# A Perceiver layer on one core: small bias, mask and gate loads moved behind the first weights and context

## The chip, the cores and the metric

The kernel runs on one core of one Trainium2 chip. The metric is the device time of one execution in microseconds (us), as the median of several runs.

## The reference

One layer of a Perceiver on 4 sequences of 128 tokens with 512 features, in float32. Three blocks follow each other, each added to x: cross attention onto a context of 4 x 2048 rows (16 heads of 64), self attention (16 heads of 32), and a gated mixture of attention experts. Cut to what matters here:

```python
x = x + xattn(layernorm(x), ctx, ctx, Wq, bq, Wk, bk, Wv, bv, Wo, bo)
#   q = query @ Wq + bq; k = ctx @ Wk + bk; v = ctx @ Wv + bv
#   softmax(q k^T / 8) v, all heads side by side, @ Wo + bo
x = x + attn(layernorm(x), head_mask, qkv_w, qkv_b, fc_w, fc_b)
#   q, k, v = (x @ qkv_w^T + qkv_b) * head_mask per head
x = x + ffn(layernorm(x), sim_matrix, gates, q_proj, k_proj, v_proj, o_proj)
#   logits = l2norm(x) @ l2norm(sim_matrix) - sigmoid(gates)
```

The change concerns how the small vectors bq, bk, bv, bo (1024 or 512 values each), the head mask, the first two parts of qkv_b and the gates come into the core's memory (SBUF).

## The kernel before, in words

Each engine runs its own instruction list, written out by hand in one function per engine in `layer` (L916): `_(sp)` L1041 issues most transfers, `_(pool)` L1103, `_(pe)` L1153 (TensorE), `_(act)` L1321 (ScalarE) and `_(dve)` L1438 (VectorE). Semaphores order them. A class `Plan` lays down which step each product belongs to.

Float32 products are made of three passes over a high and a low part: a tile is cast to its high part by ScalarE, and VectorE or GpSimd (POOL) subtracts it from the source to get the low part. So nothing can enter TensorE before its transfer has landed, ScalarE has cast it and one of the other two has subtracted.

The head of the kernel (`G.first`, L141) makes the first half of the values of sequence 0 (items v0 to v15, one per chunk of 128 context rows, 12 matmuls each, L1185), the transposes of the normalised x (item x, L1276) and the eight query products (q0 to q7, L1287), which are stored to memory and read back later. Then come 64 rounds of key products (L1209), scores (L1226), softmax and weighing (L1261), with the later values and output products between them, and then the self attention and the experts.

The transfers of the head, in the order in which SP issues them (L1069 to L1087): four parts of Wv (`raw_v`, 256 KB each), context chunk 0 (256 KB), x (4 x 256 KB), context chunks 1 to 3 (256 KB each), a 1024 KB block with chunks 4 to 7, Wq (4 x 512 KB), two parts of Wk, two 1024 KB blocks with chunks 8 to 15, and then bkT (L1082) and bvT (L1083). These two are loaded element by element: 1024 values of 4 bytes, each to a place of its own. Only then SP waits for the low parts of the first weights (`pre_lo`, L1084), issues half of Wo (L1085), and goes on to the queries and the staged weights.

POOL issues at its very start bqT (L1104, 1024 values element by element) and bo_b (L1105, one row of 2 KB spread to 128 partitions, 256 KB in all), makes the identity and a tile of ones, and then issues in `pool_begin` (L365) the head mask, two element-wise parts of qkv_b (512 values each) and the gates (16 values to 128 partitions). Its next work is the low part of context chunks 1, 3, 5 and so on (L1112), and the stores of the queries (L1128). After them it waits for bo_b and adds it to x (L1133).

Who reads the small tiles: ScalarE waits for bq at L1361, ahead of the whole first list, and VectorE at L1492; bq itself is used at L1381, as bias of a query's eviction. bk is first used by ScalarE at L1391, behind the wait of L1386, bv by VectorE at L1574 (wait at L1577). x with bo added is needed at L1570. The gates are read at L586, the mask and qkv_b's parts at L750, both in the last quarter of the kernel.

Of the kernel before, what the change touches and what calls it, by code (L numbers as in the profile page):

```python
# [915 lines left out]
def layer(nc, Z, M, x, ctx, Wq, bq, Wk, bk, Wv, bv, Wo, bo, q_s, self_w, qkv_b, fc_b, head_maskT, gates,  # L916
# [14 lines left out]
    with ExitStack() as stack:  # L931
# [108 lines left out]
        @block.sync  # L1040
        def _(sp):  # L1041
            def load(item):
                n = G.staged.index(item)
                if n >= STAGE_SLOTS:
                    part_free(sp, G.staged[n - STAGE_SLOTS])
                slot = G.slot[item]
                src = Wk[item[1] % NP] if item[0] == "wk" else Wv[item[1] % 2, :, item[2] * BANK:(item[2] + 1) * BANK]
                sp.dma_start(M.stage[:, slot], src).then_inc(filled[slot], 16)

            def load_chunk(b, n):  # L1050
                if b > 0:
                    sp.wait_ge(k_psum, STEPS * b - SB + n // SB + 1)
                    sp.wait_ge(v_psum, NC * (2 * b - 1) + n + SB)
                if b == 0 and n < SB:
                    src = ctx[0, 0].rearrange("p (c t) -> p c t", c=C)[:, :, n * P:(n + 1) * P]
                    sp.dma_start(chunk_of(ctx_raw, n), src).then_inc(chunk_in[n], 16)
                elif n % SB == 0:
                    src = (ctx[b, n // SB] if b < NB else self_w[n // SB]).rearrange("p (c t) -> p c t", c=C)
                    sp.dma_start(ctx_raw[:, :, n * P:n * P + BANK], src).then_inc(block_in[n // SB], 16)

            def load_q(i):
                b, j = divmod(i, NP)
                if b == 0:
                    sp.wait_ge(q_stored[j % QBUFS], 16 * (j // QBUFS + 1))
                if i >= 2:
                    sp.wait_ge(s_psum, 2 * SB * (i - 1))
                sp.dma_start(q[:, i % 2], q_s[j, :, b * P:(b + 1) * P]).then_inc(q_in[i % 2], 16)

            for c in range(C):  # L1069
                sp.dma_start(raw[c], Wv[0, :, c * BANK:(c + 1) * BANK]).then_inc(pre_in[c], 16)  # L1070
            load_chunk(0, 0)
            for b in range(NB):
                sp.dma_start(xs[:, b], x[b]).then_inc(x_in[b], 16)
            for n in range(1, 5):
                load_chunk(0, n)
            for c in range(C):
                sp.dma_start(wq[:, c], Wq[:, c]).then_inc(wq_in, 16)
            for i in range(2):
                sp.dma_start(raw[C + i], Wk[i]).then_inc(pre_in[C + i], 16)
            for n in range(8, NC, SB):  # L1080
                load_chunk(0, n)
            sp.dma_start(bkT[:], bk.rearrange("(j p) -> p j", p=P), allow_slow_non_contiguous=True).then_inc(bias_in, 16)  # L1082
            sp.dma_start(bvT[:], bv.rearrange("(j p) -> p j", p=P), allow_slow_non_contiguous=True).then_inc(bias_in, 16)  # L1083
            sp.wait_ge(pre_lo, len(PRE))  # L1084
            sp.dma_start(wo[:], Wo[:, :HALF]).then_inc(wo_in, 16)  # L1085
            for i in range(2):
                load_q(i)  # L1087
            for item in G.loads:
                if item[0] == "q":
                    load_q(item[1])  # L1090
                elif item[0] == "ctx":
                    load_chunk(*item[1:])
                elif item[0] == "wo":
                    k = item[1]
                    sp.wait_ge(o_psum, outs_of(k - 1)[-1] + 1)
                    sp.dma_start(wo[:], Wo[:, k % 2 * HALF:(k % 2 + 1) * HALF]).then_inc(wo_in, 16)
                else:
                    load(item)

            tail.sync(sp, X, projections, fc_b, qkv_b, out)  # L1100

        @block.gpsimd
        def _(pool):  # L1103
            pool.dma_start(bqT[:], bq.rearrange("(j p) -> p j", p=P), allow_slow_non_contiguous=True).then_inc(bq_in, 16)  # L1104
            pool.dma_start(bo_b[:], bo.rearrange("(a d) -> a d", a=1).broadcast_to([P, D])).then_inc(bo_in, 16)  # L1105
            make_identity(nc, pool, ident, id_ready)
            nc.gpsimd.memset(ones[:], 1.0).then_inc(ones_ready, 1)
            tail.pool_begin(pool, head_maskT, qkv_b, gates)

            def chunk_rest(b, n):  # L1110
                pool.wait_ge(chi_done, NC * b + n + 1)
                nc.gpsimd.tensor_tensor(chunk_of(ctxT[:, 1], n), chunk_of(ctx_raw, n), chunk_of(ctxT[:, 0], n).bitcast(F32), ALU.subtract).then_inc(clo_pool, 1)  # L1112

            def mask_rows(item):
                _, b, n = item
                if n == SCALED.start:
                    pool.wait_ge(tail.hm_in, 48)
                chunk_loaded(pool, b, n)
                rows = chunk_of(ctx_raw, n)
                nc.gpsimd.tensor_tensor(rows, rows, tail.hmT[:, :, None].broadcast_to([P, C, P]), ALU.mult).then_inc(scaled_done, 1)  # L1120

            chunk_rest(0, 1)
            chunk_rest(0, 3)
            for j in range(NP):
                if 2 * j + 5 < NC:
                    chunk_rest(0, 2 * j + 5)
                pool.wait_ge(q_done, j + 1)
                pool.dma_start(q_s[j], q_out[:, j % QBUFS]).then_inc(q_stored[j % QBUFS], 16)  # L1128

            pool.wait_ge(bo_in, 16)  # L1130
            pool.wait_ge(ln[5], NB)
            for b in range(NB):
                nc.gpsimd.tensor_tensor(xs[:, b], xs[:, b], bo_b[:], ALU.add).then_inc(xbo_done, 1)  # L1133
            for r in range(G.ROUNDS):
                for item in G.splits[2 * r] + G.splits[2 * r + 1] + G.late[r]:
                    if item[0] == "ctx":
                        if item[1] == NB and item[2] in SCALED:
                            mask_rows(item)
                        if item[2] not in LO_BY_DVE[item[1]]:
                            chunk_rest(item[1], item[2])  # L1140
                    else:
                        pool.wait_ge(whi_done, G.weight_count[item])
                        source, hi, lo = weight_parts(Z, M, item, M.stage[:, G.slot[item]])
                        nc.gpsimd.tensor_tensor(lo, source, hi.bitcast(F32), ALU.subtract).then_inc(wlo_done, 1)  # L1144
                for item in G.items(r):
                    tail.pool(pool, X, item, sim_matrix)
            for i in range(QBUFS):
                pool.wait_ge(q_stored[i], 16 * (NP // QBUFS))
            for item in G.rest:
                tail.pool(pool, X, item, sim_matrix)  # L1150
# [170 lines left out]
        def _(act):  # L1321
# [36 lines left out]
            act.wait_ge(ln[2], 1)  # L1358
            nc.scalar.activation(std[:], var[:], ACT.Sqrt).then_inc(ln[3], 1)
            split_hi(("ctx", 0, 3))  # L1360
            act.wait_ge(bq_in, 16)  # L1361
            for item in G.first:
                if item[0] == "x":
                    for b in range(NB):
                        act.wait_ge(xT_psum, b + 1)
                        nc.scalar.copy(xhi[:, :, b * P:(b + 1) * P], ps[:, QB + b].rearrange("p (c t) -> p c t", c=C)
                                       ).then_inc(xhi_done, 1)
                    for j in range(2):
                        query_weight(j)
                    for n in range(C, len(PRE)):  # L1370
                        pre_split(n)
                    for n in (6, 7):
                        split_hi(("ctx", 0, n))
                elif item[0] == "v" and item[2] + 4 < NC and item[2] not in (2, 3):
                    split_hi(("ctx", 0, item[2] + 4))
                elif item[0] == "q":
                    j = item[1]
                    act.wait_ge(q_psum, j + 1)
                    if j >= QBUFS:
                        act.wait_ge(q_stored[j % QBUFS], 16 * (j // QBUFS))  # L1380
                    nc.scalar.activation(q_out[:, j % QBUFS], ps[:, QB + j % 2, :TOK], ACT.Identity, bias=bqT[:, j:j + 1]  # L1381
                                         ).then_inc(q_done, 1)
                    if j + 2 < NP:
                        query_weight(j + 2)
# [53 lines left out]
        def _(dve):  # L1438
# [50 lines left out]
            for b in range(NB):  # L1489
                nc.vector.tensor_scalar(xn[:, b], xs[:, b], mv[:, b, 0:1], rstd[:, b:b + 1],  # L1490
                                        ALU.subtract, ALU.mult).then_inc(ln[5], 1)
            dve.wait_ge(bq_in, 16)  # L1492
            for item in G.first:
                if item[0] == "v":
                    value_out(item)
# [183 lines left out]
```

## Time and profile before

| what | value |
|---|---|
| median of 3 runs | 1373.46 us (1372.05 to 1374.89) |
| the profiled execution's own time | 1371.43 us |
| its span, first to last instruction | 1369.6 us |
| mean granted TensorE clock | 0.990 |
| busy: TensorE matmuls | 1320.4 us (96%) |
| busy: VectorE | 891.1 us (65%) |
| busy: ScalarE | 496.4 us (36%) |
| busy: POOL | 174.9 us (13%) |
| moved by DMA | 74.10 MB |

A busy engine is not necessarily the bound, and a share over the span says nothing about one stage: the first 30 us of this kernel are read apart from the rest below. Transfers issued by SP go through the queue that the profile names q1, those of POOL through q0.

### The profile page before, as it was taken

The numbers are of one execution on the slowest core, as the hardware profiler recorded it, in microseconds if no ns is written. First come the engines' busy times: TensorE is split into PE (matmuls) and PEld (weight loads), VectorE is DVE, ScalarE is ACT, GpSimd is POOL, SyncE is SP. The second block draws the span as 40 slices with busy tenths as digits, with TensorE's granted clock in tenths as the row PEclk, the third lists the DMA queues.
The fourth block names the chain that finished last, engine by engine and source line by source line (L and its number), as shares of the span: only waits on it lengthen the run. The fifth ranks groups of instructions, "written<-read, shape, count | busy, mean of one in ns | idle before, by whom it ended". The sixth has DMA issues, their size and how long they took to land.

```text
span 1369.6 us, 22355 instructions
## 1 busy us (share of the span) xinstructions
PE 1320.4 (96%) x9196; PEld 1091.7 (80%) x9196; DVE 891.1 (65%) x1280; ACT 496.4 (36%) x686; POOL 174.9 (13%) x140
## 2 busy tenths in 40 slices
PE   6999999989999999999999999999999988899999
PEld 5888888878878887788788878878787876788887
DVE  6528854695467458835764696457655557979779
ACT  4326522453145216513441363136213455421210
POOL 2211100230010003200100140011000500000030
PEclk9999999999999999999999999999999999899999
DMA  8201100230020005000200050010001321124300
GB/s 297 76 26 35 34 11 8 85 125 10 9 72 13 11 9 189 26 3 9 74 18 3 21 191 11 3 56 21 1 3 62 124 94 32 54 70 147 100 1 31
DMA packets 41731, 74.10 MB, mean 54 GB/s; under 512 B 5696, under 2 KB 11856, under 8 KB 40608
## 3 DMA queue, kind: packets, MB, share of 16 engines
q1 hardware_dynamic: 40720, 70.28, 15.5%
q0 software_dynamic: 912, 2.41, 0.5%
q8 instruction: 74, 1.21, 0.4%
q14 instruction: 25, 0.20, 0.0%
HBM read 69.53 MB, written 3.15 MB: 53 GB/s over the span
## 4 chain that ended last, share of the span: by engine, by line
PE 86%; DVE 11%; issue 2%; DMA 1%; ACT 0%; SPq 0%; DVEq 0%
PE b_ps L1185 26%; PE b_ps L1209 19%; PE b_ps L483 9%; PE b_ps L1226 9%; PE b_ps L1261 9%; PE b_ps L406 3%; PE b_ps L509 3%; DVE b_mx L1524 3%; PE b_ps L1195 2%; PE b_ps L1287 2%; PE b_ps L1241 1%; DVE b_prob L1542 1%; DVE b_ctxT L1441 1%; DVE b_mx L1531 1%; DVE b_mx L1529 1%
## 5 line engine op out<-in xcount | busy, mean ns | idle before, releaser
L1185 PE MATMUL b_ps<-wv,b_ctxT 128*128 128x512 f32 x1536 | 358.4, 393 | 11.1 <-DVE b_ctxT L1441 11.1
L1209 PE MATMUL b_ps<-b_ctxT,wk 128*128 128x512 f32 x1536 | 366.9, 394 | 1.2 <-DVE x L1466 1.2
L1185 PEld LDWEIGHTS b_ps<-wv,b_ctxT 128*128 128x128 f32 x1536 | 288.0, 189 | 74.3 <-issue 14.7
L1209 PEld LDWEIGHTS b_ps<-b_ctxT,wk 128*128 128x128 f32 x1536 | 285.8, 188 | 68.4 <-issue 8.3
L1391 ACT ACTIVATE b_kst<-b_ps,b_bkT 128x512 f32<-128x512 f32 x128 | 87.9, 687 | 508.2 <-PE b_ps L1209 508.0
L1458 DVE COPY b_V<-b_ps 128x512 f32<-128x512 f32 x128 | 88.3, 691 | 218.1 <-PE b_ps L1185 218.1
L1542 DVE TENSOR_TENSOR b_prob<-b_prob,b_ps 128x2048 f32<-128x2048 f32 x64 | 143.5, 2283 | 57.6 <-PE b_ps L1241 57.6
L1261 PE MATMUL b_ps<-b_prob,b_V 128*64 128x128 f32 x2048 | 139.7, 279 | 0.2 <-issue 0.2
L1408 ACT ACTIVATE b_prob<-b_prob 128x2048 f32<-128x2048 f32 x64 | 122.4, 1914 | 42.7 <-DVE b_prob L1542 42.7
L1402 ACT COPY b_prob<-b_ps 128x1024 f32<-128x1024 f32 x128 | 124.2, 1015 | 35.7 <-PE b_ps L1226 35.6
L1226 PEld LDWEIGHTS b_ps<-b_q,b_kst 64*128 64x128 f32 x2048 | 120.3, 187 | 20.3 <-issue 18.1
L1226 PE MATMUL b_ps<-b_q,b_kst 64*128 64x128 f32 x2048 | 133.8, 279 | 2.3 <-ACT b_kst L1391 1.5
L1261 PEld LDWEIGHTS b_ps<-b_prob,b_V 128*64 128x64 f32 x2048 | 116.4, 139 | 8.1 <-issue 0.9
L1144 POOL TENSOR_TENSOR wk<-stage,wk 128x512 fp32r<-128x512 f32 x30 | 39.8, 1327 | 623.4 <-ACT wk L1340 623.4
L1551 DVE TENSOR_TENSOR b_sm<-b_prob,b_sm 128x1024 f32<-128x1024 f32 x60 | 76.2, 1270 | 41.8 <-ACT b_prob L1408 37.9
L483 PE MATMUL b_ps<-b_ctxT,t_hhi 128*128 128x512 f32 x384 | 97.7, 392 | 0.0
L1524 DVE TENSOR_TENSOR b_mx<-b_ps,b_mx 128x1024 f32<-128x1024 f32 x64 | 78.1, 1220 | 8.8 <-ACT b_prob L1402 5.5
L483 PEld LDWEIGHTS b_ps<-b_ctxT,t_hhi 128*128 128x128 f32 x384 | 71.3, 188 | 14.7 <-issue 0.2
L1112 POOL TENSOR_TENSOR b_ctxT<-b_ctx_raw,b_ctxT 128x512 fp32r<-128x512 f32 x45 | 62.1, 1393 | 109.5 <-ACT b_ctxT L1331 109.4
L604 ACT CAST b_ctxT<-t_raw 128x2048 fp32r<-128x2048 f32 x16 | 30.7, 1917 | 86.8 <-PE b_ps L483 69.9
L1144 POOL TENSOR_TENSOR wv<-stage,wv 128x512 fp32r<-128x512 f32 x28 | 39.2, 1401 | 153.2 <-ACT wv L1340 153.2
L483 PE MATMUL b_ps<-b_ctxT,t_hlo 128*128 128x512 f32 x192 | 51.4, 389 | 0.0
(206 smaller groups left out, 1197.7 us busy)
## 6 DMA issues: line engine op xcount, KB each, us to landing
b_ctx_raw<-in_ctx SPq DMA_DIRECT2D x15, 1024.0 KB, 6.7
b_wo<-in_Wo SPq DMA_DIRECT2D x8, 1024.0 KB, 4.9
stage<-in_Wk SPq DMA_DIRECT2D x30, 256.0 KB, 2.8
stage<-in_Wv SPq DMA_DIRECT2D x28, 256.0 KB, 3.0
b_ctx_raw<-in_self_w SPq DMA_DIRECT2D x4, 1024.0 KB, 5.4
t_raw<-in_q_proj SPq DMA_DIRECT2D x16, 256.0 KB, 4.4
t_raw<-in_k_proj SPq DMA_DIRECT2D x16, 256.0 KB, 3.3
t_raw<-in_v_proj SPq DMA_DIRECT2D x16, 256.0 KB, 3.7
```

Of the source, the lines that this page charges most:

```text
L483: mm = nc.tensor.matmul(ps, hh[:, b, c], ww[:, c], start=i == 0, stop=i == len(terms) - 1)
L1144: nc.gpsimd.tensor_tensor(lo, source, hi.bitcast(F32), ALU.subtract).then_inc(wlo_done, 1)
L1185: mm = nc.tensor.matmul(ps[:, G.bank[item]], ctxT[:, a, k, n * P:(n + 1) * P], wv[:, w, k], start=m == 0, stop=m == len(terms) - 1)
L1209: mm = nc.tensor.matmul(ps[:, G.bank["k", t]], wk[:, i % 2, w, k], ctxT[:, a, k, s * BANK:(s + 1) * BANK], start=m == 0, stop=m == len(ter ...
L1226: mm = nc.tensor.matmul(ps[:, SCB + 2 * (t % 2) + h, c * P:(c + 1) * P], kst[rows, t % 2, c * P:(c + 1) * P], q[rows, i % 2], start=True, ...
L1261: mm = nc.tensor.matmul(ps[rows, OB, 0:P], V[:, c, col:col + HD], weights, start=c == 0, stop=c == NC - 1)
L1391: nc.scalar.activation(kst[:, t % 2], ps[:, G.bank["k", t]], ACT.Identity, bias=bkT[:, t // SB % NP:t // SB % NP + 1]).then_inc(k_out, 1)
L1402: nc.scalar.copy(prob[:, unit % UNITS, :, s * SB:(s + 1) * SB], ps[:, at:at + 2].rearrange("p h (c t) -> p h c t", c=SB)).then_inc(s_out, 1)
L1408: nc.scalar.activation(p, p, ACT.Exp, scale=SCALE).then_inc(exp_done, 1)
L1458: nc.vector.tensor_copy(V[:, n], ps[:, G.bank[item]]).then_inc(v_out, 1)
L1524: nc.vector.tensor_tensor(mx[:], ps[:, at:at + 2].rearrange("p h (c t) -> p h c t", c=SB), so_far, ALU.max).then_inc(top_done, 1)
L1542: nc.vector.tensor_tensor(p, p, top, ALU.subtract).then_inc(sub_done, 1)
```

## The change

- SP: the wait for the low parts of the first weights comes ahead of bkT and bvT, and so do all transfers above it; Wo's first half and what follows come behind the two.
- POOL: nothing is loaded ahead of the identity. bqT is issued behind the low part of context chunk 1. bo_b and the four loads of `pool_begin` come behind the last store of a query.
- ScalarE waits for bq at the eviction of q0 instead of ahead of the first list; VectorE's wait for bq goes.

```diff
@@ sync @@
             for n in range(8, NC, SB):
                 load_chunk(0, n)
+            sp.wait_ge(pre_lo, len(PRE))
             sp.dma_start(bkT[:], bk.rearrange("(j p) -> p j", p=P), allow_slow_non_contiguous=True).then_inc(bias_in, 16)
             sp.dma_start(bvT[:], bv.rearrange("(j p) -> p j", p=P), allow_slow_non_contiguous=True).then_inc(bias_in, 16)
-            sp.wait_ge(pre_lo, len(PRE))
             sp.dma_start(wo[:], Wo[:, :HALF]).then_inc(wo_in, 16)
@@ gpsimd @@
-            pool.dma_start(bqT[:], bq.rearrange("(j p) -> p j", p=P), allow_slow_non_contiguous=True).then_inc(bq_in, 16)
-            pool.dma_start(bo_b[:], bo.rearrange("(a d) -> a d", a=1).broadcast_to([P, D])).then_inc(bo_in, 16)
             make_identity(nc, pool, ident, id_ready)
             nc.gpsimd.memset(ones[:], 1.0).then_inc(ones_ready, 1)
-            tail.pool_begin(pool, head_maskT, qkv_b, gates)
...
             chunk_rest(0, 1)
+            pool.dma_start(bqT[:], bq.rearrange("(j p) -> p j", p=P), allow_slow_non_contiguous=True).then_inc(bq_in, 16)
             chunk_rest(0, 3)
             for j in range(NP):
...
                 pool.dma_start(q_s[j], q_out[:, j % QBUFS]).then_inc(q_stored[j % QBUFS], 16)
+            pool.dma_start(bo_b[:], bo.rearrange("(a d) -> a d", a=1).broadcast_to([P, D])).then_inc(bo_in, 16)
+            tail.pool_begin(pool, head_maskT, qkv_b, gates)
             pool.wait_ge(bo_in, 16)
@@ scalar @@
             split_hi(("ctx", 0, 3))
-            act.wait_ge(bq_in, 16)
...
                     act.wait_ge(q_psum, j + 1)
+                    if j == 0:
+                        act.wait_ge(bq_in, 16)
@@ vector @@
-            dve.wait_ge(bq_in, 16)
             for item in G.first:
```

## Rows read from the trace of the kernel before

**Rows 1.** The page's chain of work that ended last, shares of the span by engine.

```profile
PE 86%; DVE 11%; issue 2%; DMA 1%; ACT 0%; SPq 0%; DVEq 0%
```

**Rows 2.** The same chain in order of time, head: start us, us, what.

```profile
2.59 7.02 DMA b_ctx_raw<-in_ctx
...
9.63 0.63 ACT b_ctxT L1331
...
10.28 0.70 DVE b_ctxT L1441
...
11.12 13.16 PE b_ps L1185 x48
```

**Rows 3.** Waits of TensorE, 0 to 100 us: us in total, times, longest.

```profile
PE b_ps L1185 <- DVE b_ctxT L1441: 11.1, 1, 11.1
```

**Rows 4.** Timeline, POOL at its start: start us, us, engine line op [idle before].

```profile
1.28 1.06 POOL L1104 DMA_DIRECT2D b_bqT<-in_bq  x1 [0.83 <-POOLq L1670]
2.33 0.57 POOL L1105 DMA_DIRECT2D b_bo_b<-in_bo  x1
```

**Rows 5.** DMA queues, 0 to 6 us, SP's queue: packets, MB, share of 16 engines.

```profile
q1 hardware_dynamic: 530, 0.97, 54.4%
```

**Rows 6.** DMA queues, 0 to 8 us.

```profile
q1 hardware_dynamic: 891, 1.24, 52.1%
q0 software_dynamic: 115, 0.27, 19.4%
```

**Rows 7.** DMA queues, 0 to 9 us, SP's queue.

```profile
q1 hardware_dynamic: 1246, 1.60, 57.7%
```

**Rows 8.** DMA queues, 5 to 9.6 us.

```profile
q1 hardware_dynamic: 969, 1.08, 71.1%
q0 software_dynamic: 174, 0.27, 30.7%
```

**Rows 9.** Timeline, ScalarE's first casts of Wv.

```profile
4.72 2.01 ACT L1345 CAST wv<-b_raw_v 128x512 fp32r<-128x512 f32 x3 [2.70 <-DMA b_raw_v<-in_Wv]
```

**Rows 10.** TensorE by form, 11 to 16 us and 16 to 24 us: count, busy, mean ns.

```profile
L1185 PE MATMUL b_ps<-wv,b_ctxT 128*128 128x512 f32 x13 | 5.2, 577 | 11.1 <-DVE b_ctxT L1441 11.1
L1185 PE MATMUL b_ps<-wv,b_ctxT 128*128 128x512 f32 x37 | 8.6, 390 | 0.0
```

**Rows 11.** Timeline, POOL's first two low parts and VectorE's normalising of x.

```profile
14.37 1.28 POOL L1112 TENSOR_TENSOR b_ctxT<-b_ctx_raw,b_ctxT 128x512 fp32r<-128x512 f32 x1 [7.93 <-ACT b_ctxT L1331]
...
16.76 3.86 DVE L1490 TENSOR_SCALAR b_xn<-x,b_mv,b_rstd 128x512 f32<-128x512 f32 x4
...
17.10 1.35 POOL L1112 TENSOR_TENSOR b_ctxT<-b_ctx_raw,b_ctxT 128x512 fp32r<-128x512 f32 x1 [1.45 <-ACT b_ctxT L1331]
```

**Rows 12.** DMA issues of the first 60 us: KB each, median us to landing.

```profile
b_bqT<-in_bq POOLq DMA_DIRECT2D x1, 4.0 KB, 5.2
...
b_bkT<-in_bk SPq DMA_DIRECT2D x1, 4.0 KB, 11.5
```

**Rows 13.** Timeline, ScalarE's first eviction of a query.

```profile
34.25 0.69 ACT L1381 ACTIVATE b_q_out<-b_ps,b_bqT 128x512 f32<-128x512 f32 x1 [3.28 <-PE b_ps L1287]
```

**Rows 14.** Timeline, SP's issue of bkT, bvT and Wo.

```profile
17.22 3.46 SPq L1082 DMA_DIRECT2D b_bkT<-in_bk  x1
...
20.72 4.89 SPq L1083 DMA_DIRECT2D b_bvT<-in_bv  x1
...
30.29 0.34 SPq L1085 DMA_DIRECT2D b_wo<-in_Wo  x1
```

**Rows 15.** Timeline, first uses of the key bias and of a staged weight.

```profile
83.27 0.69 ACT L1391 ACTIVATE b_kst<-b_ps,b_bkT 128x512 f32<-128x512 f32 x1 [2.09 <-PE b_ps L1209]
...
105.11 1.29 POOL L1144 TENSOR_TENSOR wk<-stage,wk 128x512 fp32r<-128x512 f32 x1 [18.07 <-ACT wk L1340]
```

**Rows 16.** VectorE's wait for x with bo added: duration ns, first and last start us.

```profile
L1570 DVEq EVENT_SEMAPHORE  x1: 21/21/21, 140.0 to 140.0; - x1
```

**Rows 17.** ScalarE's first use of the gates: duration ns, first and last start us.

```profile
L586 ACT ACTIVATE gate<-gate x1: 228/228/228, 1022.4 to 1022.4; 128x16 f32<-128x16 f32 x1
```

## The prediction

> **What bounds the kernel now.** I read the page's chain first: 86% of the span is TensorE [rows 1]. So a change counts if it makes TensorE start earlier, wait less or do less. This one touches no matmul. The second view is the chain in order of time: it opens with the transfer of context chunk 0, issued at 2.59 and landed at 9.61, then ScalarE's cast, VectorE's subtraction to 10.98, and TensorE from 11.12 [rows 2]. The third is TensorE's waits over the first 100 us: there is one, 11.1 us long, and it is this one [rows 3]. From 11.12 on the engine is fed without a gap. The small loads can give back only a part of these 11.1 us, as long as nothing behind them becomes late.
>
> What stands ahead of chunk 0? SP's queue is served in order: four parts of Wv and chunk 0, five times 256 KB, 1.31 MB. It had moved 1.24 MB by 8 us and 1.60 MB by 9 us [rows 6, 7], so chunk 0's last byte moved at about 8.2, and 1.4 us later it counted as landed. In the same 8 us POOL's queue took 19.4% of the 16 DMA engines' time, 1.55 us of each [rows 6]: bqT and the row of bo, both issued before 2.9 us [rows 4], and the little ones behind them. Between 5 and 9.6 us the two queues together show 102% [rows 8]; the engines were full, and what POOL's queue got SP's did not.
>
> **The change part by part.**
>
> POOL's loads out of the head: this is the term that matters, and the trace has no head without them. I bound it. By share: all the engine time that they took before chunk 0's last byte comes back, 1.55 us [rows 6]. By rate: SP's queue moved 1.24 - 0.97 = 0.27 MB from 6 to 8 us, and 0.36 MB in the next single microsecond [rows 5 to 7]; at that pace the 0.27 MB take 0.75 us instead of 2, which gives 1.25 us. I take 1.4, between the two. The lower end is 0, if chunk 0 was held by something else. The upper end is set by ScalarE: its first cast begins at 4.72, three take 2.01 us [rows 9]; four of them at 0.67, chunk 0's cast of 0.63, the subtraction of 0.70 and the two handovers of 0.02 and 0.14 [rows 2] end at 8.89, and 11.12 - 8.89 = 2.2 us.
>
> Does TensorE keep what it gains? Its first matmuls are slow: 13 of them fall into 11.12 to 16 at a mean of 577 ns, afterwards 37 in 8 us at 390 ns (they overlap, one starts each 0.22 us) [rows 10]. So chunk 0's twelve last until about 15.9, and chunk 1's low part is ready at 14.37 + 1.28 = 15.65 [rows 11]: only 0.3 us of slack. Chunk 1 stands behind x in the same queue, so POOL's loads held it as long as chunk 0, and I let it move by the same 1.4. I take the slow stretch as unchanged, as the engine has done nothing before it in either kernel. Chunk 3 ends the run of 48: TensorE wants it at 24.28 - 12 x 0.22 = 21.6, and POOL has it at 17.10 + 1.35 = 18.45 [rows 2, 11], a slack of 3.1 us.
>
> bqT between chunks 1 and 3 on POOL: its issue took 1.06 us [rows 4], and POOL idles 1.45 us there [rows 11]. It costs nothing; with the idle time and the 3.1 us of slack, an issue of up to 4.5 us costs TensorE nothing. bqT would be issued until about 15.3 and land 5.2 us later, as before, or 11.5 us later, as bkT did in the full SP queue [rows 12]: at 20.5 to 26.8. ScalarE needs it at 34.25 - 1.4 = 32.9 [rows 13], so the new wait in front of the first eviction of a query is hidden by 6 us at the worst. If it were not, the eviction of q0, and behind it the casts of the next query weights, would be late. The two waits taken away had been fulfilled long before, at 1.28 + 5.2 = 6.5 us [rows 4, 12]: 0.
>
> bkT and bvT behind the weights on SP: before, they were issued in the time that SP had to wait anyway, 3.46 + 4.89 us, until 25.6, and Wo followed at 30.29 [rows 14]. Now they start at 30.3 - 1.4 = 28.9, and Wo, the two first query reads and the four staged weights are behind them: Wo goes out at 37.3, 7 us late. I charge nothing. bk's first use is at 83.27, and the first staged weight's low part is made at 105.11 [rows 15], 40 us and more behind, and Wo is read only in a much later round. They stand behind every block of the head in their queue today, so their leaving takes nothing off the way of chunk 0 or 1 either.
>
> bo_b and the four loads of the mask, qkv_b and the gates behind the last query store on POOL: five issues of 0.57 to 1.06 us [rows 4], 2.9 to 5.3 us, then the wait for bo's landing, and only then x plus bo. The work queued behind is the first staged weight at 105.11, ahead of which POOL idles 18 us [rows 15]; VectorE wants x at 140.0 [rows 16], and the gates are wanted at 1022.4 [rows 17]. Landings of 5.2 to 11.5 us [rows 12] added to 5.3 us of issues still fit. Cost 0.
>
> The identity comes 1.06 + 0.57 = 1.6 us earlier on POOL [rows 4], and TensorE's one wait was not for it [rows 3]: 0.
>
> The sum is -1.4 us. On the profiled execution, which took 1371.43 us for a span of 1369.6, that is 1370.0 for a span of 1368.2. That execution lies 2.0 us below the median of the runs shown, 1373.46; from the median the forecast is **1372.0 us**.
>
> A rule against this change: bqT is now issued beside VectorE's work. In the trace VectorE normalises x from 16.76 to 20.62 [rows 11], just behind the place to which bqT goes. The Trainium skill, page "SBUF — State Buffer", section "SBUF: two separate sides", says that a transfer issued from GpSimd can't write its descriptors while VectorE runs an SBUF-to-SBUF operation in a two-port mode, and lists tensor_scalar, which normalising is, among those that can enter one. No row here shows a POOL issue under it. By the first reading the sum is -1.4; by the rule it is the third rival's.
>
> **The rivals.**
>
> 1. *The loads were not what held chunk 0.* For it: SP's queue moved only 0.97 MB in its first 6 us, and POOL's small part does not explain that much; the last 1.4 us of chunk 0 are landing, not moving. Against it: the dip of SP's queue from 6 to 8 us [rows 5 to 7]. Gain near 0: 1373.4.
>
> 2. *Slower: the slow stretch is paid twice.* The place is TensorE between chunks 0 and 1. If chunk 0 comes 1.4 us earlier and chunk 1 doesn't, TensorE ends chunk 0's twelve at 14.5 and idles until 15.65. Should its matmuls be slow again after that pause, they cost once more what the first cost: 12.5 matmuls in 4.9 us against 12.5 x 0.22 = 2.75, so 2.1 us, less the 0.3 us of old slack: 1375.3. It begins where chunk 1 gains less than about 1.1 us. For it: only 0.3 us of slack. Against it: both chunks are in one queue behind the same congestion, and a pause of 1.1 us is short beside the 11.1 before.
>
> 3. *bqT's issue is held by VectorE.* If it slips under the normalising, which would then end at 20.62 - 1.4 = 19.2, chunk 3's low part is ready at 20.6, TensorE wants it at 20.2: 0.4 us are lost of the 1.4: 1372.4.
>
> 4. *The change doesn't do what it says*, if the loads of POOL's end came too late for x plus bo: with 18 us of idle POOL ahead I give this next to nothing.
>
> **How the numbers follow.** Forecast (1.0 to 2.2 us gained) 0.62; first rival 0.17; slower by a second slow stretch 0.09; bqT held 0.07; something not named 0.05. A measurement of this kernel tells about 0.2% from no change, 2.75 us: its three runs spread over that much. Even the upper end, 2.2 us, is 0.16%. So most of the forecast's chance, and all of the first and third rival, counts as within 0.2%; faster by more needs the upper end and a lucky median, or a side effect that I have not seen: 0.18. Slower by more needs the second rival and more: 0.09. Range: the low end takes the 2.2 us and as much again for the spread of a median, 1369.4; the high end is the second rival's, 1375.3.
>
> **What would show it.** Right: POOL's queue is empty until about 14 us; chunk 0 lands near 8.2; TensorE starts at 9.7 and its run of 48 ends near 22.9, still with one wait in 100 us; bqT's issue fits between the two subtractions; Wo is issued near 37 and nobody waits for it; the span is 1.4 us shorter and everything behind 25 us is only shifted. Wrong: a start near 11 (first rival); a second wait of TensorE ahead of chunk 1 with slow matmuls behind it (second), or ahead of chunk 3 (third); ScalarE waiting for bqT at the first query eviction; a span that changes by more than the start does, which would mean that the small loads matter somewhere that I have called covered.

## The result, and the profile after

Over 22 runs of each kernel, taken in turn, the median went from 1372.28 to 1370.20 us: a ratio of 0.9985, 95% interval [0.9979, 0.9991], or 2.1 us [1.2 to 2.9]. The three runs that the forecast counted from had put the kernel before 1.2 us higher than 22 do. The profiled execution after took 1370.32 us for a span of 1368.5; before it was 1371.43 for 1369.6.

The chain of waits in order of time, kernel after (start us, us, what):

```profile
2.60 5.07 DMA b_ctx_raw<-in_ctx
...
7.69 0.63 ACT b_ctxT L1331
...
8.34 0.70 DVE b_ctxT L1442
...
9.18 13.52 PE b_ps L1185 x48
```

Its waits of TensorE over the first 100 us:

```profile
PE b_ps L1185 <- DVE b_ctxT L1442: 9.2, 1, 9.2
```

Chunk 0 lands in 5.07 us instead of 7.02 [rows 2], the two steps behind it take what they took, and TensorE starts 1.94 us earlier. It still has one wait and no other. But its first 48 matmuls take 13.52 us instead of 13.16, so at their end only 24.28 - 22.70 = 1.58 us are left.

The DMA queues after, 0 to 8 us (packets, MB, share of 16 engines); POOL's queue has no row any more:

```profile
q1 hardware_dynamic: 1322, 1.72, 72.3%
```

SP's queue moved 1.72 MB where it had moved 1.24 [rows 6].

The timeline after: the moved transfers, and the steps that stand next to them on POOL and ScalarE:

```profile
11.92 1.28 POOL L1109 TENSOR_TENSOR b_ctxT<-b_ctx_raw,b_ctxT 128x512 fp32r<-128x512 f32 x1 [10.35 <-ACT b_ctxT L1331]
...
13.13 1.04 POOL L1120 DMA_DIRECT2D b_bqT<-in_bq  x1
...
14.75 1.35 POOL L1109 TENSOR_TENSOR b_ctxT<-b_ctx_raw,b_ctxT 128x512 fp32r<-128x512 f32 x1 [0.57 <-ACT b_ctxT L1331]
...
28.70 0.39 SPq L1083 DMA_DIRECT2D b_bkT<-in_bk  x1
29.14 0.58 SPq L1084 DMA_DIRECT2D b_bvT<-in_bv  x1
...
29.76 0.58 SPq L1085 DMA_DIRECT2D b_wo<-in_Wo  x1
...
32.66 0.69 ACT L1382 ACTIVATE b_q_out<-b_ps,b_bqT 128x512 f32<-128x512 f32 x1 [3.29 <-PE b_ps L1287]
```

bqT's issue fits between POOL's two low parts, and the first query eviction still waits for TensorE alone (3.29 us; 3.28 before [rows 13]). The late bo_b costs POOL a wait of 1.34 us ahead of x plus bo, which ends at 89.9 us, and 13.65 us of idle follow before the next low part, so nothing behind it is late. bkT and bvT show what I had not expected: 0.39 and 0.58 us of issue, against 3.46 and 4.89 in the full queue [rows 14].

The shift is nearly the same all through the middle. VectorE's operations start 1.5 to 1.6 us earlier than before from 25 to 1120 us, 1.3 us earlier at 1134 and 1.1 to 1.2 from 1199 on; the span is 1.1 us shorter. In both places where the shift shrinks, TensorE's granted clock is lower after than before: 0.68 against 0.74 from 1120 to 1130 us, and 0.70 against 0.93 from 1140 to 1150. TensorE has gaps there in both kernels. That the lower clock is what took these 0.4 us is argued, not shown.

### The profile page after: what moved, and what is told of

It is laid out like the page before. It is cut to its first block, busy times and chain, and to the rows that moved or that the text cites. A ratio compares the mean times of both kernels' runs of the same rounds, so it can differ in the third digit from the quotient of the medians.

```text
span 1368.5 us, 22354 instructions
## 1 busy us (share of the span) xinstructions
PE 1322.0 (97%) x9196; PEld 1092.9 (80%) x9196; DVE 890.8 (65%) x1280; ACT 496.5 (36%) x686; POOL 174.8 (13%) x140
## 4 chain that ended last, share of the span: by engine, by line
PE 86%; DVE 11%; issue 2%; DMA 0%; ACT 0%; SPq 0%; DVEq 0%
PE b_ps L1185 26%; PE b_ps L1209 19%; PE b_ps L483 9%; PE b_ps L1226 9%; PE b_ps L1261 9%; PE b_ps L406 3%; PE b_ps L509 3%; DVE b_mx L1524 3%; PE b_ps L1195 2%; PE b_ps L1287 2%; DVE b_prob L1542 1%; PE b_ps L1241 1%; DVE b_ctxT L1442 1%; DVE b_mx L1531 1%; PE b_ps L411 1%
```

## The experiments

All of them start from the changed kernel, unless it is said otherwise, and each ratio is to the kernel before in runs taken in turn with it. The columns of the chain that matter are the start of TensorE, the length of its first 48 matmuls and their end:

| kernel | start | 48 matmuls | end | ratio [95%] |
|---|---|---|---|---|
| before | 11.12 | 13.16 | 24.28 | 1 |
| after | 9.18 | 13.52 | 22.70 | 0.9985 [0.9979, 0.9991] |
| e1 POOL's part only | 9.47 | 13.80 | 23.27 | 0.9978 [0.9969, 0.9987] |
| e2 SP's part only | 11.67 | 13.23 | 24.90 | 0.9998 [0.9989, 1.0007] |
| e3 bqT at the head | 10.18 | 13.29 | 23.47 | 0.9984 [0.9975, 0.9993] |
| e4 bo_b at the head | 10.97 | 13.62 | 24.59 | 0.9990 [0.9981, 0.9998] |
| e5 mask, qkv_b, gates at the head | 9.72 | 13.57 | 23.29 | 0.9991 [0.9982, 1.0000] |
| e6 bqT one place later | 9.53 | 12.97 | 22.50 | 0.9981 [0.9972, 0.9990] |
| e7 28 matmuls ahead | 10.94 | 11.07 | 22.01 | 0.9986 [0.9977, 0.9995] |
| e8 finer waits | 9.03 | 13.57 | 22.60 | 0.9977 [0.9969, 0.9986] |
| e9 256 KB of other rows at the head | 9.88 | 13.66 | 23.54 | 0.9989 [0.9980, 0.9998] |
| e10 20 matmuls ahead | 9.15 | 12.60, with a pause of 1.2 | 21.75 | 0.9979 [0.9970, 0.9988] |
| e11 and chunk 1 ahead of x | 9.91 | 11.13 | 21.04 | 0.9966 [0.9953, 0.9978] |
| e12 and finer waits | 8.35 | 10.94 | 19.28 | 0.9964 [0.9950, 0.9977] |

**Whose part is it?** e1 keeps POOL's edits and puts SP's back, as the diff shows; e2 starts from the kernel before and moves the same wait the other way, with no other edit:

```diff
-            sp.wait_ge(pre_lo, len(PRE))
             sp.dma_start(bkT[:], ...)
             sp.dma_start(bvT[:], ...)
+            sp.wait_ge(pre_lo, len(PRE))
```

> Only POOL's part of the change; bkT and bvT stay ahead of SP's wait. Theory (POOL's loads shared the DMA engines with the first weights and context chunk 0): the whole effect is here; TensorE starts at 9.2 us as in the changed kernel (11.1 before), ratio to before about 0.9985. Rival (it is SP's part that matters): TensorE starts near 11.1 and the ratio is 1.000.

> Only SP's part of the change; POOL loads everything at its start as before. Theory: nothing, TensorE starts at 11.1 us, ratio 1.000 within 0.001; the two SP issues shrink to 0.4 and 0.6 us as in the changed kernel, since the queue is empty by then. Rival: start near 9.2 us, ratio 0.9985.

e1 has the early start (9.47) and the ratio, e2 neither (11.67, and its interval takes in 1). The rival that SP's part matters falls. e2 also shows 0.39 and 0.58 us for the issues of bkT and bvT, and e1, where they stand in the full queue, 3.89 and 4.89. The changed kernel, e1, e6 and e10 have the same transfers ahead of TensorE's start and begin at 9.18, 9.47, 9.53 and 9.15; in e8, with the same transfers too, chunk 0 lands at 8.14 against 7.67 after. So the start of one execution is good to some 0.5 us. The gap between the kernels with POOL's loads at the head (11.12 and 11.67) and those without is three times that and more.

**Which load?** One group at a time goes back to POOL's start, and its line at the late place goes:

```diff
+            pool.dma_start(bqT[:], ...)          # e3;   e4: bo_b
             make_identity(nc, pool, ident, id_ready)
             nc.gpsimd.memset(ones[:], 1.0).then_inc(ones_ready, 1)
+            tail.pool_begin(pool, head_maskT, qkv_b, gates)   # e5
```

> The changed kernel, but bqT (1024 values, element by element) is loaded at POOL's start again. If engine time is what counts, by the share that is left when the 256 KB of bo are priced at the 0.33 MB per us of the full queue (0.8 us of 1.55), bqT costs about 0.4 us: start at 9.6 us. If small elements hold the engines far longer than their bytes, it costs most of the 1.9 us: start at 10.5 us or later. If only bytes count, nothing: 9.2 us.

> The changed kernel, but bo_b (256 KB) is loaded at POOL's start again. By bytes, 0.26 MB at 0.33 MB per us: 0.8 us, start at 10.0 us. If the small elements are what costs, nothing much: start at 9.3 us.

> The changed kernel, but the mask, the two element-wise parts of qkv_b and the gates are loaded at POOL's start again, behind the identity. They are issued from 1.6 to 4.2 us here, earlier than in the kernel before (3.8 to 6.4 us), so they meet chunk 0 in full. By engine share, what bqT and bo leave of 1.55 us: 0.4 us, start of TensorE at 9.6 us. If they land too late to meet chunk 0: 9.2 us.

From 9.4, the mean of the starts of after, e1 and e6, bqT costs 0.8 us, bo_b 1.6 and the other four 0.3, which is inside the spread. The three add up to 2.7 us, more than the 1.7 and 2.3 by which the kernel before and e2 start later; as far as single executions tell, they partly hide one another. The one load with bytes costs most, twice what its bytes would, but bqT's 4 KB cost something too, so bytes alone don't set the price. The times of whole runs are too close to rank the three.

**Bytes, or the one row?** e9 leaves bo_b late and loads 256 KB of other data at the same place, 128 rows of 2 KB that differ:

```diff
+        extra = at("extra", [P, D], attn_at + 4 * D)
...
+            pool.dma_start(extra[:], Wo[:, NP - 1]).then_inc(bo_in, 16)
             make_identity(nc, pool, ident, id_ready)
...
-            pool.wait_ge(bo_in, 16)
+            pool.wait_ge(bo_in, 32)
```

> The changed kernel with 256 KB more in POOL's queue at the head: 128 different rows of 2 KB out of Wo, into free memory, in place of the one row of bo that is read 128 times (that one stays at its late place). Theory (bytes on shared engines): TensorE starts 0.8 us later than in the changed kernel and its repeats (9.2 to 9.5), at 10.0 to 10.3 us. Rival (the one row read 128 times is what made bo cost 1.5 us): near 10.0 us here too but with bo's own extra cost missing, while if it starts at 11.0 as with bo at the head, it is not the repeated row but any 256 KB beside the weights that cost 1.5 us.

It starts at 9.88: 0.5 us late, no more than the spread, and 1.1 us ahead of e4, which loads bo's row at that place. The DMA queues from 0 to 8 us, first with bo's one row (e4), then with the 128 rows (e9):

```profile
q1 hardware_dynamic: 928, 1.23, 53.5%
q0 software_dynamic: 80, 0.26, 9.5%
```

```profile
q1 hardware_dynamic: 1198, 1.50, 62.8%
q0 software_dynamic: 80, 0.26, 10.2%
```

The same 0.26 MB, about the same share of the engines, and SP's queue is 0.49 MB short of the 1.72 of the changed kernel in one case and 0.22 in the other; the kernels whose POOL queue is empty there moved 1.67 to 1.89 MB. Up to 6 us the two are alike: SP's queue has moved 0.86 MB in e4 and 0.80 in e9 (1.10 after), and all 80 of POOL's packets have begun in e4, 78 of 80 in e9. They part between 6 and 8 us, again e4 first (the share adds up the packets' times, so it can pass 100%):

```profile
q1 hardware_dynamic: 463, 0.37, 70.6%
```

```profile
q1 hardware_dynamic: 766, 0.69, 112.0%
q0 software_dynamic: 2, 0.00, 0.1%
```

After, SP's queue moves 0.62 MB in these 2 us. So the distinct rows displace about their own bytes, and then SP's queue is back at its pace. Behind the one row that is read 128 times it stays slow for two more microseconds, though POOL's queue has nothing left in that stretch. The other kernels with bo_b at the head have the same dip (0.27 MB before, 0.23 in e2, there with POOL's packets still under way); e3, with bqT at the head, moves 0.66. Why a row that is read over and over holds SP's transfers stays open, and each of these figures is from one execution.

**Is POOL's issue held by VectorE?** e6 puts bqT into the midst of the normalising of x:

```diff
             chunk_rest(0, 1)
-            pool.dma_start(bqT[:], ...)
             chunk_rest(0, 3)
+            pool.dma_start(bqT[:], ...)
```

> The changed kernel, but bqT is issued one place later, between the low parts of chunks 3 and 5, that is at 16.1 us in the midst of VectorE's normalising of x (14.4 to 18.3 us). By the rule of the skill's page on SBUF the issue is held until an operation of VectorE ends: it takes 2 us or more, and POOL's third low part comes 2 us later than in the changed kernel. By the rows so far it takes 1.04 us as before. Either way TensorE is not held (it wants chunk 5 at 26.9 us), ratio as the changed kernel.

The timeline of e6, POOL and VectorE:

```profile
16.14 1.27 POOL L1121 DMA_DIRECT2D b_bqT<-in_bq  x1
17.43 1.30 POOL L1109 TENSOR_TENSOR b_ctxT<-b_ctx_raw,b_ctxT 128x512 fp32r<-128x512 f32 x1
```

```profile
14.49 4.53 DVE L1491 TENSOR_SCALAR b_xn<-x,b_mv,b_rstd 128x512 f32<-128x512 f32 x4
```

The issue takes 1.27 us, against 1.04 outside (after). That is not the 2 us and more that I drew from the Trainium skill's page "SBUF — State Buffer", section "SBUF: two separate sides"; the list that names tensor_scalar stands in the page's section "Who interferes with whom". In this execution VectorE lost more: its four operations take 4.53 us against 3.86 [rows 11], and all of that is in the last one, 2.17 us against 1.52 after. It overlaps bqT's issue and the low part behind it, and which of the two held it is not shown. POOL's third low part begins 0.9 us later than after (17.43 against 16.52), most of it the issue itself. My third rival's price was too high, and in the changed kernel the issue is over before the normalising starts.

**Can the slow first matmuls be moved out of the way?** e7 and e10 let TensorE multiply the identity with itself, into a bank that is not yet used, while it waits; the results are not read:

```diff
             pe.wait_ge(ones_ready, 1)
+            for _ in range(28):          # e10 to e12: 20
+                nc.tensor.matmul(ps[:, OB, :P], ident[:], ident[:], start=True, stop=True)
             for item in G.first:
```

> The changed kernel with 28 matmuls of the identity with itself, into a PSUM bank that is not yet used, ahead of the first values, from 1.6 us on. Theory (the first matmuls are slow because the engine had nothing to do before): the slow stretch of 12 matmuls at 628 ns falls into the empty head; chunk 0 takes 2.7 instead of 5.1 us and TensorE then waits for chunk 1, ready at 13.2 us: a pause of 1.3 us. The run of 48 ends at 13.2 + 36 x 0.227 = 21.4 instead of 22.7 us, 1.3 us better than the changed kernel, ratio to before 0.9975. My second rival (a pause of about a microsecond brings the slow stretch back): the matmuls of chunk 1 are at 628 ns again, and the run ends at 23.5 us or later. If the idle head has nothing to do with it: the slow stretch stays, end at 22.7 us.

> As the kernel with 28 identity matmuls ahead, but with 20, so that they end before chunk 0 is ready (about 8.7 us). TensorE starts chunk 0 at 9.2 to 9.5 us at full speed, ends it at 12.1 and pauses until chunk 1 is ready at 13.2 to 13.5, about 1.2 us. Theory: the matmuls of chunk 1 are at 390 ns, the run of 48 ends at 21.6 us (22.7 in the changed kernel). My second rival (a pause of a microsecond brings the slow stretch back): they are at 628 ns and the run ends at 23.8 us. Ratio to before 0.9977 or 0.999.

TensorE by form in e7: the added matmuls from 0 to 7 us (each appears as two), then the run of values from 10.6 to 22:

```profile
L1270 PE MATMUL b_ps<-ident 128*128 128x128 f32 x25 | 5.7, 426 | 1.7 <-POOL b_ones L1105 1.7
...
L1185 PE MATMUL b_ps<-wv,b_ctxT 128*128 128x512 f32 x48 | 11.3, 394 | 0.0
```

The slow stretch now falls on the added matmuls, whose mean goes from 426 ns to 281 from 7.5 us on, and all 48 values run at 394 ns. But 28 were too many: they held TensorE until 10.7 us, 1.6 us past the 9.1 at which chunk 0's low part was ready, and the run ends at 22.01 instead of the 21.4 expected. The pause I wanted to see did not come about, so e7 says nothing on my second rival. e10 does. Its waits of TensorE, and its matmuls from 13.2 to 21 us:

```profile
PE b_ps L1185 <- POOL b_ctxT L1109: 1.2, 1, 1.2
PE b_ps L1185 <- DVE b_ctxT L1444: 0.8, 1, 0.8
```

```profile
L1185 PE MATMUL b_ps<-wv,b_ctxT 128*128 128x512 f32 x34 | 8.0, 393 | 1.2 <-POOL b_ctxT L1109 1.2
```

TensorE pauses 0.8 us ahead of chunk 0 and 1.2 us ahead of chunk 1, and the matmuls behind both are fast (398 and 393 ns). In this execution a pause of the rival's length, 1.1 us, does not bring the slow stretch back; that speaks against the mechanism of my second rival.

**A version ahead of both.** With fast matmuls chunk 1 is late next. e11 issues its transfer ahead of x; e8 and e12 let TensorE's first chunk wait for each weight part where it is used:

```diff
             load_chunk(0, 0)
+            load_chunk(0, 1)                 # e11, e12
             for b in range(NB):
                 sp.dma_start(xs[:, b], x[b]).then_inc(x_in[b], 16)
-            for n in range(1, 5):
+            for n in range(2, 5):
...
+                if early:                               # e8, e12: the first chunk
+                    pe.wait_ge(chi_done, 1)
...
+                    if early and (a, w) == (0, 0):
+                        pe.wait_ge(pre_hi, k + 1)
+                    if early and (a, w) == (0, 1):
+                        pe.wait_ge(pre_lo, k + 1)
+                    if early and (a, k) == (1, 0):
+                        chunk_lo(pe, 0, 0)
                     mm = nc.tensor.matmul(...)
```

> The changed kernel, but TensorE's first chunk waits for each weight part and low part where it is used, in place of all of them ahead of its first matmul. It can start when ScalarE has cast chunk 0, at 8.3 us, 0.8 us earlier. If the slow stretch moves with the start, 0.7 us are kept, ratio to before 0.9980; if the slow stretch ends at a time of its own, 0.4 us or less are kept.

> As the kernel with 20 identity matmuls, and chunk 1's transfer issued ahead of x instead of behind it. Theory: chunk 1 is ready 2 us earlier, TensorE does not pause, the run of 48 takes 10.9 us and ends at 20.3 us, 2.4 us ahead of the changed kernel; ratio to before 0.9968. Rival (x becomes late): x lands 0.8 us later, its normalising ends near 19.2 us, still ahead of the transposes at 20.3; if it ends later, TensorE waits there and the gain is smaller.

> As the one before, and TensorE's first chunk waits for each part where it is used. Start at 8.4 to 8.8 us, the run of 48 ends at 19.7 us, ratio to before 0.9963. Rival: the normalised x, ready near 19.2 us, now holds the transposes, and nothing more is gained.

The chain of e12:

```profile
1.71 6.63 PE b_ps L1280 x40
8.35 10.94 PE b_ps L1195 x48
```

e8 alone is at 0.9977 and can't be told from the changed kernel; its run of 48 ends 0.1 us earlier, inside the spread of the slow stretch. It starts 0.89 us behind chunk 0's landing where the changed kernel takes 1.51, so the finer waits save 0.6 us at that place, and a later landing hid them. e11 started late (chunk 0 landed only at 8.4 us) and still ends its run at 21.04: no pause, 11.13 us. e12 ends at 19.28, 3.4 us ahead of the changed kernel, and the transposes did not wait for x. Both have intervals below the changed kernel's: 0.9966 [0.9953, 0.9978] and 0.9964 [0.9950, 0.9977], medians of 1367.5 and 1367.4 us over 5 runs each. Each is measured against the kernel before, not against the changed kernel itself. Between e11 and e12 the finer waits add nothing that the times can tell.

## Why the prediction was right, and where its steps missed

*The place and the sign* were right: TensorE is fed without a gap behind its first wait, POOL's loads stood beside the transfers that end that wait, and taking them away moves the whole kernel. e1 and e2 show that all of it is POOL's part. I had held a change of this size to be too small to tell from none; with 22 runs of each kernel the interval ends at 0.9991.

*The size of the first term* was too small: 1.4 us forecast, 1.94 in the profile after. Against the kernel before, e1 and e6 give 1.6; against e2, which has the same loads at its head, after, e1 and e6 give 2.1 to 2.5. The price by share took the time of POOL's packets for what they cost SP's queue. bo's row used 9.5% of 8 us, 0.76 us, and put TensorE's start off by 1.6; bqT used 11.6%, 0.93 us, and put it off by 0.8. The share is off in both directions. The price by rate counted only the dip from 6 to 8 us, but SP's queue was behind at 6 us already, with 0.97 MB [rows 5] against 1.10 after. Nor did full engines mean a full rate: from 5 to 9.6 us the two queues show 102% and move 1.35 MB before [rows 8], while after SP's alone shows 97% and moves 1.53. The upper end of 2.2 us was no bound either, as it took ScalarE's first cast as fixed at 4.72 us; after, it begins at 3.83.

*"I take the slow stretch as unchanged"* missed. It was 0.36 us longer after, and that is why 1.58 of the 1.94 us were kept. Nothing ties it to the change: the run of 48 took between 12.97 and 13.80 us in the kernels of the table that have nothing ahead of it, with POOL's loads or without. That the 1.4 us of the sum lie so near the 1.58 is luck: a first term 0.5 us too small and a slow stretch 0.36 us longer offset each other.

*Chunk 1 moving by the same as chunk 0* was too careful: its low part was ready at 13.20 instead of 15.65, 2.45 us earlier. The 0.3 us of slack never came into play.

*bqT between the chunks*, *the new wait of ScalarE* and *the late bo_b* cost nothing, as forecast. bqT landed 6.3 us after its issue, inside the bounds of 5.2 and 11.5.

*Wo going out 7 us late* was wrong, though it cost nothing either way. I took SP's 3.46 and 4.89 us as the price of issuing 1024 elements. They were the time that SP stood in front of a full queue; behind the wait the two take 0.97 us, and Wo goes out at 29.76, earlier than the 30.29 of before.

*The absolute time* came out at 1370.2 for a forecast of 1372.0: the gain was 0.6 us larger, and the median of three from which I counted lay 1.2 us above that of 22. The 0.6 us say little: the gain's interval, 1.2 to 2.9 us, holds the forecast as well.

*The rivals.* That the loads held nothing is ruled out by the start of 9.18. The second slow stretch did not occur, and e10 shows no sign of its mechanism. bqT was not held; it was issued at 13.13, ahead of the normalising, so the changed kernel did not put the third rival to the test, and e6 did.

## What to carry to other kernels

Look at what else is in the DMA engines while the first operands are on their way, whichever engine issued it, and move what is read late behind them; in this kernel a row spread to all partitions cost most, ahead of the element-wise vectors. The share of engine time that a small transfer uses does not tell what it costs its neighbours: 0.76 us of it cost 1.6 here, and 0.93 cost 0.8. The issue time of a transfer in a full queue is the queue's, not the transfer's. Where TensorE has to wait for its first operands anyway, a few matmuls nobody reads can take the slow start, if they end before the operands come; then look for what is late next.

## What the runs showed of the hardware

- The first matmuls after TensorE's idle start begin 0.43 us apart, the pace of 512 columns at 1.2 GHz, and then 0.23 us apart, near that of 2.4 GHz. In the ten kernels with nothing ahead of them 9 to 13 are slow, each 0.2 us dearer. The view of windows gives a granted clock of 1.00 in that stretch, but the trace has no clock record there: the first begins at 15.38 us before and at 14.24 after, within 0.3 us of the start of the last slow matmul, and the view shows 1.00 where there is none. So only durations show the slow stretch.

- The Trainium skill, page "TensorE: Matmul & The Clock Gate", section "Part 1: The HAM clock gate", says that the number of slow first matmuls is variable from run to run; the 9 to 13 of these kernels, one execution each, agree.

- The later part has a spread of its own. In e7 the shift against the kernel before falls from 2.3 us at 1070 to 1.0 at 1083: 24 matmuls of L406 take 5.96 us instead of 4.42. From 1071 to 1077 us the granted clock is 0.72 in e7, a mean of both levels, and 1.00 before. In both TensorE stands idle for 2.0 us just ahead of these matmuls, so the idle time alone does not decide it. e1, e4 and e9 show the lower clock there too, the other kernels do not.

A change of 2 us in this kernel is therefore read more surely from the head of two traces than from the ends of two runs, and better from several traces than from two.
